# Attention matrices issued between a scan step's two broadcasts, the second layer's weights loaded after the gathers, its shared products moved to VectorE

## The diff under test

In the first phase of the scan the attention matrices' matmuls are issued after the broadcast of B and before the broadcast of C, no longer after the sums of the step. SyncE waits for the last four gathers of the last choice before it loads the second layer's expert weights. In the shared part of the second layer ScalarE makes only the tanh, from PSUM; VectorE makes the two products from PSUM, those of the first half ahead of the router's logits and those of the second half behind the copy of the tile owners. TensorE makes the second half's four gate and up products together, ahead of the rank matmuls, once VectorE has done the first half. The base sums' last banks change from 3, 4, 5, 6 to 5, 6, 3, 4.

```diff
@@ -169,7 +169,6 @@
         self.hidT_ones = new("hidT_ones")
         self.wgu_in = new("wgu_in")
         self.sh_gated = new("sh_gated")
-        self.sh_copied = new("sh_copied")
         self.sh_half = new("sh_half")


@@ -332,7 +331,6 @@
         r1.close()
         r1 = ExitStack()
         sh_gate = sb("sh_gate", [P, T], on=r1)
-        sh_up = sb("sh_up", [P, T], on=r1)
         sh_tanh = sb("sh_tanh", [P, T], on=r1)
         shT1 = sb("shT1", [P, T], on=r1)
         r1.close()
@@ -589,7 +587,7 @@
         LOGIT_BANKS = ((5, 3), (0, 0))
         RANK_AT = ((7, 0), (6, 0))
         COUNT_AT = ((7, NT * E0), (7, 0))
-        BASE_BANK = ((5, 6, 3, 2), (3, 4, 5, 6))
+        BASE_BANK = ((5, 6, 3, 2), (5, 6, 3, 4))
         LATE_TURN_BANK = {5: 2, 6: 1, 7: 4, 8: 0}
         HIDDEN_BANK = (6, 6, 6, 6, 4, 2, 4, 2)
         DECAY_BANK = (2, 4)
@@ -710,6 +708,9 @@


                     sp.wait_ge(lp.y_psum, ly.done + ly.tiles)
+                    for t in range(R):
+                        t += choice_fetch(ly, NT - R, K0 - 1)
+                        sp.wait_ge(lp.gathered[t % R], fetch_count(ly, t, 1))
                     for e in (slice(0, E1 // 2), slice(E1 // 2, E1)):
                         for k in range(2):
                             for g, name in enumerate(("L1_ffn_Wg", "L1_ffn_Wu")):
@@ -799,17 +800,6 @@

             for ly in layers:
                 ls = ly.s
-                if ly.i == 1:
-
-                    for c in range(2):
-                        h = sh_tanh[:, cols(c)]
-                        pool.wait_ge(a.sh_gated, c + 1)
-                        pool.tensor_tensor(h, h, sh_gate[:, cols(c)], ALU.mult).then_inc(a.sh_half, 1)
-                        pool.wait_ge(a.sh_half, 3 * c + 1)
-                        pool.tensor_tensor(h, h, sh_gate[:, cols(c)], ALU.add).then_inc(a.sh_half, 1)
-                        pool.wait_ge(a.sh_half, 3 * c + 2)
-                        pool.tensor_tensor(shT1[:, cols(c)], h, sh_up[:, cols(c)], ALU.mult).then_inc(a.sh_half, 1)
-
                 if ly.i == 0:
                     pool.wait_ge(a.shT_ones, 1)
                 pool.wait_ge(ls.exped, 1)
@@ -1002,12 +992,10 @@
                          bank[:, LATE_TURN_BANK[n], 0:DM].rearrange("p (k t) -> p k t", k=2)
                          ).then_inc(norm.turned, 1)

-            def shared_copied(c):
-
-                ls = layers[1].s
-                for g, dst in enumerate((sh_gate, sh_up)):
-                    act.wait_ge(ls.sh_psum, 2 * c + g + 1)
-                    act.copy(dst[:, cols(c)], bank[:, 3 + g]).then_inc(a.sh_copied, 1)
+            def shared_tanh(c):
+
+                act.wait_ge(layers[1].s.sh_psum, 2 * c + 1)
+                act.activation(sh_tanh[:, cols(c)], bank[:, 3], ACT.Tanh, scale=0.5).then_inc(a.sh_gated, 1)

             def act_choice(ly, n):

@@ -1044,11 +1032,7 @@
                         if 0 <= j1 < NT:
                             deviation(norm_count("moe1", j1))
                     for c in range(2):
-                        shared_copied(c)
-
-                        act.wait_ge(a.sh_copied, 2 * c + 2)
-                        act.activation(sh_tanh[:, cols(c)], sh_gate[:, cols(c)], ACT.Tanh, scale=0.5
-                                       ).then_inc(a.sh_gated, 1)
+                        shared_tanh(c)
                 else:
                     for n in range(2, NSH * 2):
                         shared_hidden(n)
@@ -1266,9 +1250,9 @@

             for i in range(DS - 2):
                 broadcast_b(0, i + 2, (i + 2) // 2, i % 2)
+                attention_matrices(i)
                 broadcast_c(0, i + 1, (i + 1) // 2, 1 - i % 2)
                 ysum(0, i, i % 2)
-                attention_matrices(i)
             broadcast_c(0, DS - 1, DS // 2 - 1, 1)
             broadcast_b(1, DS, 0, 0)
             ysum(0, DS - 2, 0)
@@ -1336,8 +1320,8 @@

             def shared_gate_up(c, g, k):

-                if c and k == 0:
-                    pe.wait_ge(a.sh_copied, g + 1)
+                if c and k == 0 and g == 0:
+                    pe.wait_ge(a.sh_half, 2)
                 mm = pe.matmul(bank[:, 3 + g], (swg, swu)[g][:, k, :], xnT[:, k, cols(c)], start=k == 0, stop=k == 1)
                 if k == 1:
                     mm.then_inc(layers[1].s.sh_psum, 1)
@@ -1399,8 +1383,9 @@
                             router_logits(ly, j2)
                             if 3 <= j2 < 7:
                                 shared_gate_up(0, (j2 - 3) // 2, (j2 - 3) % 2)
-                    shared_gate_up(1, 0, 0)
-                    shared_gate_up(1, 0, 1)
+                    for g in range(2):
+                        for k in range(2):
+                            shared_gate_up(1, g, k)

                 pe.wait_ge(ls.chosen_made, (2, 1)[ly.i])
                 W = NT * ly.E
@@ -1417,9 +1402,6 @@
                                    start=j == 0, stop=j == NT - 1)
                 mm.then_inc(ls.rank_psum, 1)

-                if ly.i == 1:
-                    shared_gate_up(1, 1, 0)
-                    shared_gate_up(1, 1, 1)
                 if ly.i == 0:
                     shared_out(ly, 3)
                     for n in (4, 5):
@@ -1442,14 +1424,13 @@
                         if j == 5:
                             shared_out(ly, 4)
                     if ly.i == 1 and j >= 4 and last_of_j:
-                        pe.wait_ge(a.sh_half, 3)
-                        pe.wait_ge(a.sh_copied, 4)
+                        pe.wait_ge(a.sh_half, 2)
                         shared_out(ly, j - 4)
                 pe.wait_ge(route.owner_made, ly.i + 1)
                 pe.transpose(bank[0:1, 7, 0:P], owner[:], ident[:]).then_inc(route.owner_psum, 1)
                 pe.transpose(bank[0:NT * 8, 1, 0:P], flat(top, NT * 8), ident[:]).then_inc(route.last_psum, 1)
                 if ly.i == 1:
-                    pe.wait_ge(a.sh_half, 6)
+                    pe.wait_ge(a.sh_half, 4)
                 for j in range((5, 4)[ly.i], NT):
                     shared_out(ly, j)
                     if j == NT - 2:
@@ -1842,6 +1823,15 @@
                     j1_stats = norm_stats(j1)
                     norm_var(j1, j1_stats)

+            def shared_half(c):
+
+                dve.wait_ge(a.sh_gated, c + 1)
+                dve.scalar_tensor_tensor(sh_gate[:, cols(c)], sh_tanh[:, cols(c)], 1.0, bank[:, 3],
+                                         ALU.add, ALU.mult).then_inc(a.sh_half, 1)
+                dve.wait_ge(a.sh_half, 2 * c + 1)
+                dve.wait_ge(layers[1].s.sh_psum, 2 * c + 2)
+                dve.tensor_tensor(shT1[:, cols(c)], sh_gate[:, cols(c)], bank[:, 4], ALU.mult).then_inc(a.sh_half, 1)
+
             def softmax_part(t):

                 n, at = divmod(t - SOFT_AT, SOFT_STEP)
@@ -1868,6 +1858,7 @@
                     add_choices(layers[0], 4, 0, NT, 3)
                     for i in range(STAGE):
                         stage_step(i)
+                    shared_half(0)

                 E, K = ly.E, ly.K
                 if ly.i == 0:
@@ -1938,6 +1929,8 @@
                                   ALU.max).then_inc(ls.tok_made, 1)
                 dve.wait_ge(route.owner_psum, ly.i + 1)
                 dve.tensor_copy(owner_i[:], bank[0:1, 7, 0:P]).then_inc(route.owner_ready, 1)
+                if ly.i == 1:
+                    shared_half(1)
                 if ly.i == 0:

                     dve.memset(hidT[64:HH + 1], 1.0).then_inc(a.hidT_ones, 1)
```

## What the kernel has to compute

```python
x = x + tanh(g_xattn[0]) * ssm(ctx, layernorm(x))           # conv, selective scan over 16 states, gated
x = x + tanh(g_ffn[0]) * moe0(layernorm(x))                 # 2 shared + 32 experts, top 6, relu
x = x + tanh(g_xattn[1]) * (layernorm(x) @ softmax(q k^T)^T)  # q, k from ctx only
x = x + tanh(g_ffn[1]) * moe1(layernorm(x))                 # 1 shared + 16 experts, top 2

def step(state, xs):                 # the scan, for each of 16 state numbers in the kernel
    d_t, B_t, C_t, u_t = xs
    dA = exp(d_t[..., None] * A)
    state = state * dA + (d_t * u_t)[..., None] * B_t[:, None, :]
    return state, einsum('ben,bn->be', state, C_t)
# shared part of moe1
shared = silu(xt @ sWg) * (xt @ sWu) @ sWd
```

## Baseline

| | |
|---|---|
| time, median of 3 (lowest, highest) | 518.85 us (518.79, 523.77) |
| profiled execution, its own time | 521.28 us |
| its span in the profile | 519.2 us |
| mean granted clock of TensorE | 0.92 |
| busy share: PE, DVE, ACT, POOL | 80%, 68%, 46%, 56% |
| chain that ended last: PE, DVE, issue, DMA | 45%, 12%, 5%, 5% |
| one scan of VectorE, 128x512 (x64) | 1209 ns |
| one inflow of GpSimd, 128x512 (x64) | 1271 ns |

### Its profile

How to read it: one execution, slowest core, us unless ns; L and a number is a source line. 1 busy time by engine, 2 the same in 40 slices (tenths; PEclk the granted TensorE clock), 3 DMA queues, 4 the chain that set the end, 5 groups by cost and what they waited for, 6 DMA issues and landing times.

```text
span 519.2 us, 8778 instructions
## 1 busy us (share of the span) xinstructions
PE 415.4 (80%) x2005; PEld 290.5 (56%) x2005; DVE 350.8 (68%) x931; ACT 238.9 (46%) x600; POOL 291.6 (56%) x281
## 2 busy tenths in 40 slices
PE   3983476776768999889999999999974993899940
PEld 2421122332324456579999999999953841688830
DVE  3857886779999997845565554444455959566661
ACT  2276454445447634725556555555521651244410
POOL 5106663556667620067777776887775023677373
PEclk9985598999989999799999999999996986999975
DMA  7977899950001001466666665676669800276454
GB/s 186 218 170 137 157 309 338 338 192 1 1 1 40 1 2 40 133 192 179 189 191 182 189 188 169 133 144 170 175 183 316 241 32 5 80 191 198 127 158 141
DMA packets 77990, 78.36 MB, mean 151 GB/s; under 512 B 11102, under 2 KB 72888, under 8 KB 77944
## 3 DMA queue, kind: packets, MB, share of 16 engines
q1 hardware_dynamic: 68056, 53.46, 36.0%
q0 software_dynamic: 9888, 24.37, 19.8%
HBM read 45.34 MB, written 32.46 MB: 150 GB/s over the span
## 4 chain that ended last, share of the span: by engine, by line
PE 45%; DVE 12%; issue 5%; DMA 5%; POOL 2%; POOLq 2%; ACT 1%; DVEq 0%; SPq 0%; ACTq 0%
PE bank L1475 8%; PE bank L1509 6%; PE bank L1510 6%; PE bank L1479 5%; PE bank L1465 4%; PE bank L1491 3%; DMA xg<-y_rows,row_i 2%; PE bank L1513 2%; PE bank L1356 2%; DVE state L1654 2%; PE bank L1333 1%; DMA y_rows<-yt 1%; DVE slot_hot L1930 1%; DVE prod L1662 1%; PE bank L1182 1%
## 5 line engine op out<-in xcount | busy, mean ns | idle before, releaser
L773 POOL TENSOR_TENSOR inflow<-du,b_sb 128x512 f32<-128x512 f32 x64 | 79.7, 1271 | 47.2 <-ACT b_sb L936 45.1
L840 POOL DMA_INDIRECT xg<-xn_rows,tok_of x80 | 76.1, 951 | 39.1 <-issue 19.6
L1654 DVE TENSOR_TENSOR_SCAN state<-bank,inflow 128x512 f32<-128x512 f32 x64 | 75.7, 1209 | 15.4 <-POOL inflow L773 15.4
L1959 DVE TENSOR_SCALAR yt<-bank,wcol 128x256 f32<-128x256 f32 x110 | 53.0, 482 | 44.5 <-PE bank L1510 42.8
L1076 ACT COPY xgT<-bank 128x256 f32<-128x256 f32 x110 | 40.8, 371 | 58.7 <-PE bank L1465 58.4
L1085 ACT ACTIVATE hidT<-bank,b1T 88x128 f32<-88x128 f32 x158 | 49.0, 357 | 39.1 <-PE bank L1491 37.2
L1182 PE MATMUL bank<-prod,ident 128*128 128x512 f32 x128 | 63.3, 619 | 0.0
L1475 PE MATMUL bank<-w,xgT 128*128 x316 | 60.2, 313 | 0.0
L940 ACT ACTIVATE bank<-delta,a_neg 128x510 f32<-128x510 f32 x64 | 43.4, 693 | 26.0 <-DVE state L1654 25.6
L1509 PE MATMUL bank<-w,hidT 88*128 x158 | 47.5, 382 | 0.0
L1475 PEld LDWEIGHTS bank<-w,xgT 128*128 128x128 f32 x316 | 47.3, 190 | 0.1
(11 more groups left out here) (270 smaller groups left out, 810.8 us busy)
## 6 DMA issues: line engine op xcount, KB each, us to landing
y_rows<-yt SPq DMA_DIRECT2D x110, 128.0 KB
y_rows<-ctxT SPq DMA_DIRECT2D x26, 512.0 KB, 6.9
w<-in_L_ffn_rw SPq DMA_DIRECT2D x8, 1408.0 KB, 10.1
wgu<-in_L_ffn_Wg SPq DMA_DIRECT2D x4, 512.0 KB, 8.7
wgu<-in_L_ffn_Wu SPq DMA_DIRECT2D x4, 512.0 KB, 8.7
wd<-in_L_ffn_Wd SPq DMA_DIRECT2D x2, 1024.0 KB, 10.0
xn_rows<-xn SPq DMA_DIRECT2D x12, 128.0 KB, 1.9
xg<-xn_rows,tok_of POOLq DMA_INDIRECT x80
```

The costliest lines, as they stand in the source:

```text
L773: pool.tensor_tensor(inflow[:, slot, h], du[:, h, cols(p)], b_sb[:, slot], ALU.mult).then_inc(s.inflow_made, 1)
L840: pool.indirect_dma_start(ring_slot(ly, t), None, ly.rows, bass.IndirectOffsetOnAxis(ap=tok_of[:, t:t + 1], axis=0)).then_inc(lp.gathered[ ...
L1654: dve.tensor_tensor_scan(state[:, h], bank[:, DECAY_BANK[h]], inflow[:, slot, h], 0.0, ALU.mult, ALU.add).then_inc(s.scanned, 1)
L1959: dve.tensor_scalar(yt[:, t % R, :], bank[:, 6 + t % 2, 0:DM], wcol[:, t % 4:t % 4 + 1], None, ALU.mult).then_inc(lp.y_made, 1)
```

## On the chip

The edit saved 3.7% of the run time.

The changed kernel took 501.14 us, the median of 4 runs (499.40 to 502.57), beside 519.58 us for the kernel before (518.79 to 523.77). The ratio is 0.9628, 95% interval 0.9567 to 0.9689: faster by 3.7%. The profiled execution's own time was 502.57 us, its span 500.8 us, 18.4 us shorter than the span before.

What follows compares the result with a forecast made beforehand. VectorE was taken to be on the path all through the scan's first phase. From 518.85 us it took off 14.5 for the scan and 6 for gathers and steps, and added 5.3 for the router: 503.7 us, range 499 to 510.

Steps and rivals of the forecast that it cites:

- The largest term: First scan phase: ten steps of 49.18 us fall to VectorE's 3.42 us each once the matmuls move; 14.5 us off.
- Two smaller terms: Between the layers, 6 us off for gathers and later steps; in the second layer's router, 5.3 us added.
- The feared other side: Scan: TensorE's matmuls of about 1 us hold back C and products, gathers stay slow: 522 us; chance of slower 0.02.
- The gathers between the layers: Between the layers: a fourth-choice gather, 8.12 us beside the weight load, takes about 3 us alone; 5 us off.
- the eight steps behind them: Steps after the gathers: 1 us off, since TensorE idles less and is sooner at full clock.
- The router: Second layer's router: pays 5.3 us together for the moved shared products.
- The first and the last: Router: 2.5 us for tanh and two products ahead of the logits; 1.3 us for second-half products before row numbers.
- The second: Router: four gate and up products ahead of the rank matmuls add some 1.5 us.
- the sum's claim that these costs are all: Router: 2.5, 1.5 and 1.3 us make 5.3 us together, with no saving counted against them.

## Review

### Why it came out as it did: the prediction point by point

The forecast was 503.7 us within 499 to 510, and the kernel took 501.14 us. The largest term was right in mechanism and size. Two smaller terms were off, in opposite directions, so that the total is closer than its parts, by luck.

**The main cause is the scan's order.** With the matmuls moved between the two broadcasts and nothing else changed, the kernel took 503.2 us beside 520.1, ratio 0.9694, where the whole change has 0.9628. The prediction took off 14.5 us for it, from ten steps that lasted 49.18 us where a free step lasts 3.42. The trace shows 14.36 us up to the first layer's last output tile. The reason given was also the right one: ScalarE executes its program in order, its copy of B stood behind the take-out of q, k or the energies, and that waited for a matmul issued only after the step's products. With TensorE's order left as before and only the take-outs moved one step later, behind the copy, the scan ended as early as with the matmuls moved, the last output tile came 13.6 us earlier than before, and the kernel took 505.1 us. The feared other side, that the matmul before the broadcast of C holds back the products, did not come: the matmul takes 1.02 us and ends before VectorE's products do, and the steps are 3.42 us.

**The gathers between the layers** were put at 5 us off, since one gather (the last of the fourth choice) took 8.12 us beside the weights' load and was estimated at 3 us alone, and the eight steps behind them at 1 us. The traces of before and after seem to agree, with 6.3 and 0.9 us. But SyncE's wait added alone brought the time only to 516.5 us beside 520.1, ratio 0.9953, 2.4 us (0.5 to 4.3). The direction was right and the term more than twice too large. The step that failed is the one that charges 5 us of this gather to the load. With the load untouched three other traces have 10.9 to 11.3 us from the last tile to the first of the eight steps, not 14.5, and four traces with the wait have 8.1 to 8.2. Among these seven the gather that the first step waits for took, from its issue to the step, 7.1 to 7.6 us with the load beside it and 4.4 to 4.5 without: 3 us, not 5. In the profile of before two gathers' issues on GpSimd happened to fall beside VectorE's long additions and took 2.63 and 2.68 us, which put the slow gather's issue 3.0 us later than in the kernel with only the matmuls moved; the wait does not remove that. The load, begun later, was still done in time: the DMA engines' share is 1.12 in the stretch up to 410.08 us and 0.09 from there to 421.25, ahead of the second layer's first tile.

**The router** was to cost 5.3 us more: 2.5 for the tanh and two products ahead of the logits, 1.5 for the gate and up products ahead of the rank matmuls, 1.3 for the second half's products ahead of the row numbers. The first and the last came about as said: the logits are taken 3.64 us behind the last transposed block, where it was 1.07, which is 2.6 us, and the last stretch, from the gathers' indices to the first expert tile, is 1.4 us longer at full clock (8.90 us, with only the shared products moved, against 7.5). The second was too small. From the logits to the rank matmuls' end it takes 2.2 us longer, and that is net of 0.8 us that VectorE's making of `chosen` got shorter; the rank matmuls start at 409.35 us, 3.15 us behind the end of `chosen` at 406.20, because the four gate and up products (6.04 us of matmuls at a mean granted clock of 0.61) stand ahead of them.

The step that failed is the sum's claim that these costs are all. It left out what GpSimd's departure frees. `chosen` started beside a GpSimd product and took 1.12 us; after the change it took 0.29:

```profile
424.61 1.26 POOL L807 TENSOR_TENSOR sh_tanh<-sh_tanh,sh_gate 128x512 f32<-128x512 f32 x1 [23.94 <-ACT sh_tanh L1050]
...
424.90 1.12 DVE L1737 TENSOR_TENSOR chosen<-cut,logits 128x128 bf16<-128x128 f32 x1
```

And VectorE's steps from the rank matmuls' end to the gathers' indices took 15.79 us before and 11.17 after, 4.6 us less. Of the operations in them four, `tile_end`, `row_i`, `slot_i` and `slot_f`, on 16 columns each, took 1.26, 1.18, 1.24 and 1.24 us, each until within 0.05 us of the end of the GpSimd product beside it; without GpSimd they take 0.17 or 0.18 us:

```profile
412.07 0.17 DVE L1893 TENSOR_SCALAR row_i<-top 128x16 int32<-128x16 f32 x1
412.28 0.17 DVE L1894 TENSOR_SCALAR tile_i<-row_i 128x16 int32<-128x16 int32 x1
412.37 0.17 DVE L1895 TENSOR_SCALAR slot_i<-row_i 128x16 int32<-128x16 int32 x1
412.57 0.17 DVE L1896 CAST tile_h<-tile_i 128x16 f16<-128x16 int32 x1
412.65 0.17 DVE L1897 CAST slot_f<-slot_i 128x16 f32<-128x16 int32 x1
```

This is the timeline of after; in the kernel before the same lines with GpSimd's products beside them were:

```profile
429.96 1.26 POOL L807 TENSOR_TENSOR sh_tanh<-sh_tanh,sh_gate 128x512 f32<-128x512 f32 x1 [1.25 <-ACT sh_tanh L1050]
430.07 1.18 DVE L1902 TENSOR_SCALAR row_i<-top 128x16 int32<-128x16 f32 x1
431.28 0.17 DVE L1903 TENSOR_SCALAR tile_i<-row_i 128x16 int32<-128x16 int32 x1
431.30 1.28 POOL L809 TENSOR_TENSOR sh_tanh<-sh_tanh,sh_gate 128x512 f32<-128x512 f32 x1
431.37 1.24 DVE L1904 TENSOR_SCALAR slot_i<-row_i 128x16 int32<-128x16 int32 x1
```

`row_i` starts at 430.07 and ends at 431.25, `slot_i` at 431.37 and 432.61: the ends of the two products, 431.22 and 432.58, to within 0.03 us. `tile_i`, which ran between two products, took 0.17. With five products of 1.04 us put on GpSimd at this place, three of VectorE's operations were held again and the stretch was 13.26 us. The Trainium skill states this in SBUF — State Buffer, section "Who interferes with whom": VectorE and GpSimd share a pair of ports, and of two instructions that need it the one that comes second blocks until the other has finished. By that rule, the traces agree: 1.2 us beside a product of 1.3 us, 0.17 alone.

**What the moved shared products cost in all.** Moved to VectorE in the kernel before, with nothing else changed, they left the time as it was (520.4 us beside 520.1, ratio 0.9993), and with them back on GpSimd the changed kernel took 502.2 us, with a ratio (0.9620) that does not differ from the changed kernel's (0.9628). The interval of the first (0.9956 to 1.0029) leaves at most 1.5 us of cost, and by the traces the move costs 0.6 to 1.2 us (an estimate from single traces: 30.1 against 28.9 us from the last transposed block to the first expert tile where the end of it ran at full clock, 32.1 against 31.5 where it did not), not 5.3. So the 503.7 us were 2.6 us too high: about 4.5 us too much for the router, against some 3.5 us too much hoped from the gathers and the steps, with the rest in the spread of single runs. How much the wait and the shared products together add to the moved matmuls is not settled: the ratios of the moved matmuls alone and of the whole change, 0.9694 and 0.9628, have intervals that overlap.

### What to carry to other kernels

When an engine works off two streams in order, look for a take-out that waits for a producer's late issue and has the next link of a recurrence behind it: moving either one, the producer earlier or the take-out later, removes the wait, and here each alone brought the first layer's end 14.3 and 13.6 us forward in a 519 us kernel. When work is moved off an engine, price what it held back while it ran, too: small operations that are as long as a large one beside them are the mark of it. And a transfer's duration in one profile is to be taken apart before it is put into a sum: here 8.12 us were a held issue (2.68 us) and a slow transfer, and the issue of the gather before it had been held too. A second trace shows which of these come back.

### What was not expected of the hardware

An operation of VectorE on 16 columns (0.17 us alone) lasts to the end of a GpSimd product that started before it, to within 0.05 us: 1.18 to 1.26 us in four cases of the kernel before, and 0.75 to 1.03 in three with added products of 1.04 us.

A GpSimd product of 128x512 took 1.04 us with the same tile as both inputs, and 1.26 to 1.28 us with two different ones (one took 1.40, with a VectorE operation beside its start).

GpSimd's issue of a gather took 0.95 us as a rule and 2.68 us beside VectorE's addition of 128x2048: in the kernel with only the attention matmuls moved it started at 370.82, and it ended at 373.50, 0.82 us after the addition's end at 372.68. All eight traces have an issue of 2.68 us beside an addition of this size, and issues that meet only a part of an addition end 0.8 us after it as well (1.75 us in that kernel, from 368.76 to 370.51, behind an addition that ended at 369.70).

The same stretch of the same program before the first expert tile took 7.46 us at a granted clock of 1.00 and 10.17 us at 0.69, in two kernels whose programs do not differ there. TensorE's work just ahead of it does not tell them apart: it was busy for 7.25 of the 15.79 us in both. So single profiles of this stretch differ by up to 2.7 us. The Trainium skill, in TensorE: Matmul & The Clock Gate, section "What's actually happening", gives the two levels as 1.2 and 2.4 GHz. The rows agree in the size of it: an expert tile's gate and up products (4 matmuls) took 0.87 us on the chain in a stretch at full clock and 1.71 us in the stretch at 0.69.
